# Routing counts by differences of the running sums, with 40 unread matrix products ahead of the inverse

## The edit

In `route`, the running sums get a leading column of zeros. The count of an expert is now the difference of two of their columns instead of a sum over `total`, and the sums before a column are no longer made by subtracting `total`: instead the matrix `earlier` (ones above the diagonal) becomes `less_later` (minus ones on and below it, in the order of the products), so that `before` holds the column's count of earlier partitions less its total, and is added to the running sum that includes the column. `total` is made ahead of `before`, and the scan waits for `total` alone. TensorE then makes 40 products of 128x128 by 128x512 in bf16 into a PSUM bank `unread`, and one more ahead of each of the steps 1 to 7 of the inverse; nobody reads them.

```diff
+        unread = ps("unread", [P, CH])
-        run = sb("run", [P, E_N, PAIRS])
+        run = sb("run", [P, 1 + E_N * PAIRS])
+        run_from, run_to = run[:, 0:E_N * PAIRS:PAIRS], run[:, PAIRS:1 + E_N * PAIRS:PAIRS]
...
+            def keep_busy(n):
+                for _ in range(n):
+                    nc.tensor.matmul(unread[:], k["ident_bf"][:], k["count_steps"][:, 0:CH // STEP, :],
+                                     start=True, stop=True)
             pe.wait_ge(hot_done, 1)
-            nc.tensor.matmul(before[:], k["earlier"][:], hot[:], start=True, stop=True).then_inc(counted, 1)
             nc.tensor.matmul(total[:], k["all_ones"][:], hot[:], start=True, stop=True).then_inc(counted, 1)
+            nc.tensor.matmul(before[:], k["less_later"][:], hot[:], start=True, stop=True).then_inc(counted, 1)
+            keep_busy(40)
             for m in range(PAIRS // STEP):
+                if m:
+                    keep_busy(1)
                 pe.wait_ge(rows_hot, m + 1)
...
+            nc.vector.memset(run[:, 0:1], 0.0).then_inc(zeroed, 1)
...
-            dve.wait_ge(counted, 2)
+            dve.wait_ge(counted, 1)
-            nc.vector.tensor_tensor_scan(flat(run), k["ones_row"][:], flat(total), 0.0, ALU.mult,
+            nc.vector.tensor_tensor_scan(run[:, 1:1 + E_N * PAIRS], k["ones_row"][:], flat(total), 0.0, ALU.mult,
                                          ALU.add).then_inc(small, 1)
             dve.wait_ge(small, 6)
-            nc.vector.tensor_tensor(run[:], run[:], total[:], ALU.subtract).then_inc(small, 1)
-            dve.wait_ge(small, 7)
-            nc.vector.tensor_tensor(pos[:], run[:], before[:], ALU.add).then_inc(small, 1)
-            nc.vector.tensor_reduce(count[:], total[:], AX.X, ALU.add).then_inc(small, 1)
-            dve.wait_ge(small, 9)
+            dve.wait_ge(zeroed, 1)
+            dve.wait_ge(counted, 2)
+            nc.vector.tensor_tensor(count[:], run_to, run_from, ALU.subtract).then_inc(small, 1)
+            nc.vector.tensor_tensor(flat(pos), run[:, 1:1 + E_N * PAIRS], flat(before), ALU.add).then_inc(small, 1)
+            dve.wait_ge(small, 8)
...
-        earlier = sb("earlier", [P, P], BF16)
+        less_later = sb("less_later", [P, P], BF16)
...
-                nc.gpsimd.memset(earlier[:], 1.0).then_inc(c1, 1)
+                nc.gpsimd.memset(less_later[:], -1.0).then_inc(c1, 1)
...
-                nc.gpsimd.affine_select(out=earlier[:], in_=earlier[:], compare_op=ALU.is_gt, fill=0.0, base=0,
-                                        pattern=[[1, P]], channel_multiplier=-1).then_inc(c1, 1)
+                nc.gpsimd.affine_select(out=less_later[:], in_=less_later[:], compare_op=ALU.is_ge, fill=0.0, base=0,
+                                        pattern=[[-1, P]], channel_multiplier=1).then_inc(c1, 1)
```

More of the change, by code:

```diff
@@ L1170, in route @@
         spare, pair0, wrap = sb("spare", [P, XTILES]), sb("pair0", [P, XTILES]), sb("wrap", [P, XTILES])
-        exp_done, small = sem("exp_done"), sem("small")
+        exp_done, small, zeroed = sem("exp_done"), sem("small"), sem("zeroed")
         hot_done, counted = sem("hot_done"), sem("counted")
@@ L1248, in _ @@
                                     ALU.is_gt).then_inc(small, 1)
+            dve.wait_ge(small, 9)
+            nc.vector.tensor_reduce(ntile[:], more[:], AX.X, ALU.add).then_inc(small, 1)
             dve.wait_ge(small, 10)
-            nc.vector.tensor_reduce(ntile[:], more[:], AX.X, ALU.add).then_inc(small, 1)
-            dve.wait_ge(small, 11)
             nc.vector.tensor_tensor_scan(end[:], k["ones_row"][:, 0:E_N], ntile[:], 0.0, ALU.mult,
                                          ALU.add).then_inc(small, 1)
+            dve.wait_ge(small, 11)
@@ L1254, in _ @@
+            nc.vector.tensor_tensor(shift[:], end[:], ntile[:], ALU.subtract).then_inc(small, 1)
             dve.wait_ge(small, 12)
-            nc.vector.tensor_tensor(shift[:], end[:], ntile[:], ALU.subtract).then_inc(small, 1)
+            nc.vector.scalar_tensor_tensor(out=shift[:], in0=shift[:], scalar=float(P), in1=run_from,
+                                           op0=ALU.mult, op1=ALU.subtract).then_inc(small, 1)
             dve.wait_ge(small, 13)
-            nc.vector.scalar_tensor_tensor(out=shift[:], in0=shift[:], scalar=float(P), in1=run[:, :, 0],
-                                           op0=ALU.mult, op1=ALU.subtract).then_inc(small, 1)
@@ L1260, in _ @@
-            dve.wait_ge(small, 14)
             nc.vector.tensor_tensor(pos[:], pos[:], shift[:].unsqueeze(2).broadcast_to([P, E_N, PAIRS]),
                                     ALU.add).then_inc(small, 1)
+            dve.wait_ge(small, 14)
+            nc.vector.tensor_tensor(sel[:], pos[:], hot[:], ALU.mult).then_inc(small, 1)
             dve.wait_ge(small, 15)
-            nc.vector.tensor_tensor(sel[:], pos[:], hot[:], ALU.mult).then_inc(small, 1)
+            nc.vector.tensor_reduce(slots[:], sel[:].rearrange("p e n -> p n e"), AX.X, ALU.add).then_inc(small, 1)
@@ L1265, in _ @@
             dve.wait_ge(small, 16)
-            nc.vector.tensor_reduce(slots[:], sel[:].rearrange("p e n -> p n e"), AX.X, ALU.add).then_inc(small, 1)
+            nc.vector.tensor_copy(slot[:], slots[:]).then_inc(small, 1)
             dve.wait_ge(small, 17)
-            nc.vector.tensor_copy(slot[:], slots[:]).then_inc(small, 1)
-            dve.wait_ge(small, 18)
             nc.vector.tensor_scalar(slot_tile_u[:], slot[:], 7, None, ALU.logical_shift_right).then_inc(small, 1)
             nc.vector.tensor_scalar(slot_row_u[:], slot[:], P - 1, None, ALU.bitwise_and).then_inc(small, 1)
-            dve.wait_ge(small, 20)
+            dve.wait_ge(small, 19)
@@ L1289, in _ @@
                                     ALU.is_ge).then_inc(small, 1)
+            dve.wait_ge(small, 20)
+            nc.vector.tensor_reduce(texp[:], past[:], AX.X, ALU.add).then_inc(small, 1)
             dve.wait_ge(small, 21)
-            nc.vector.tensor_reduce(texp[:], past[:], AX.X, ALU.add).then_inc(small, 1)
-            dve.wait_ge(small, 22)
             nc.vector.tensor_scalar(tile_expert[:], texp[:], float(E_N - 1), None, ALU.min).then_inc(small, 1)
@@ L1296, in _ @@
             nc.vector.tensor_scalar(wrap[:], inverse_parts[:, 1, :], float(P), None, ALU.mult).then_inc(small, 1)
+            dve.wait_ge(small, 23)
+            nc.vector.tensor_tensor(inverse[:], wrap[:], inverse_parts[:, 0, :], ALU.add).then_inc(small, 1)
             dve.wait_ge(small, 24)
-            nc.vector.tensor_tensor(inverse[:], wrap[:], inverse_parts[:, 0, :], ALU.add).then_inc(small, 1)
-            dve.wait_ge(small, 25)
             nc.vector.scalar_tensor_tensor(out=spare[:], in0=inverse[:], scalar=0.0, in1=k["spare_row"][:],
@@ L1302, in _ @@
             nc.vector.tensor_scalar(pair0[:], inverse[:], -1.0, 0.0, ALU.add, ALU.max).then_inc(small, 1)
-            dve.wait_ge(small, 27)
+            dve.wait_ge(small, 26)
             nc.vector.scalar_tensor_tensor(out=give[:], in0=inverse[:], scalar=-1.0, in1=spare[:], op0=ALU.add,
@@ L1306, in _ @@
             nc.vector.tensor_scalar(wrap[:], pair0[:], float(NT), float(NT), ALU.is_ge, ALU.mult).then_inc(small, 1)
-            dve.wait_ge(small, 29)
+            dve.wait_ge(small, 28)
             nc.vector.tensor_tensor(take[:], pair0[:], wrap[:], ALU.subtract).then_inc(small, 1)
@@ L1545, in hybrid_block @@
         put = [ctx.enter_context(nc.semaphore(f"put{i}")) for i in range(UNROLL)]
-        consts = {"ident": ident, "ident_bf": ident_bf, "mask": mask, "place": place, "earlier": earlier, "all_ones": all_ones,
+        consts = {"ident": ident, "ident_bf": ident_bf, "mask": mask, "place": place, "less_later": less_later, "all_ones": all_ones,
                   "count_up": count_up, "by_tile": by_tile, "count_up_bf": count_up_bf,
```

## What the kernel has to compute

```python
logits = xf @ router_w.T                             # xf: 4096 x 128, 8 experts
top_vals, top_idx = jax.lax.top_k(logits, 2)
gate = softmax(top_vals)
comb = zeros((N, 8)).at[arange(N)[:, None], top_idx].add(gate)
for e in range(8):
    h = gelu(xf @ w1[e].T)
    out = out + comb[:, e:e + 1] * (h @ w2[e].T)     # x = x + out
```

## The kernel as it stood

| | |
|---|---|
| time, median of 3 runs | 1635.16 us (1635.1 to 1643.4) |
| profiled execution, its own time | 1631.92 us |
| its span | 1630.2 us |
| busy: TensorE, VectorE, ScalarE, GpSimd | 84%, 67%, 53%, 44% of the span |
| granted TensorE clock, mean of the span | 0.895 of full speed |
| granted clock, 575.00 to 586.80 us (first route, the chain) | 0.50 |
| granted clock, 586.80 to 603.80 us (first route, the inverse) | 0.50 |

### One profiled run, no edit

The page is one execution under the profiler, slowest core; times in us unless marked ns, Lnnn a source line. Parts: engine busy times, 40 slices in busy tenths (PEclk is TensorE's granted clock), DMA queues, the critical chain, the costliest instruction groups (busy, mean ns, idle before and its releaser), DMA issues. The chain is left out here.

```text
span 1630.2 us, 40326 instructions
## 1 busy us (share of the span) xinstructions
PE 1362.5 (84%) x12202; PEld 749.7 (46%) x12205; DVE 1095.5 (67%) x2445; ACT 867.4 (53%) x1382; POOL 712.4 (44%) x1348
## 2 busy tenths in 40 slices
PE   3669999999998659989476899999999975789981
PEld 2323333433333638778433243333433335578871
DVE  6768998899975762222286789999899947522223
ACT  2427777777767113333243377777777740333333
POOL 6612222323222627777574132332323234477773
PEclk9759999999999559999777699999999985699996
DMA  4943222222234201111369122221222331011126
GB/s 134 318 146 115 67 72 66 68 64 70 72 107 109 76 9 49 50 51 51 92 201 318 59 72 64 70 72 57 77 64 68 89 95 50 19 52 50 50 52 166
DMA packets 146064, 143.87 MB, mean 88 GB/s; under 512 B 21136, under 2 KB 130896, under 8 KB 145744
## 3 DMA queue, kind: packets, MB, share of 16 engines
q1 hardware_dynamic: 134576, 122.71, 24.6%
q0 software_dynamic: 9216, 18.89, 4.1%
q10 hardware_dynamic: 2208, 1.51, 0.3%
HBM read 71.47 MB, written 70.78 MB: 87 GB/s over the span
## 5 line engine op out<-in xcount | busy, mean ns | idle before, releaser
L424 DVE TENSOR_REDUCE ways<-ab_ring 128x2 f32<-128x512 f32 (+2 forms) x558 | 351.6, 685 | 43.4 <-PE ab_ring L373 25.4
L424 DVE TENSOR_REDUCE ways<-aa_ring 128x2 f32<-128x512 f32 (+2 forms) x540 | 340.3, 685 | 51.4 <-PE aa_ring L373 20.6
L897 ACT ACTIVATE ab_prob<-ab_st 128x1024 f32<-128x1024 f32 (+3 forms) x384 | 294.8, 808 | 80.8 <-PE ab_st L942 76.3
L897 ACT ACTIVATE aa_prob<-aa_st 128x1024 f32<-128x1024 f32 (+3 forms) x384 | 295.0, 808 | 76.0 <-PE aa_st L942 71.5
L859 POOL TENSOR_SCALAR_AFFINE_SELECT aa_prob<-aa_prob 128x512 f32<-128x512 f32 x128 | 82.7, 646 | 296.6 <-ACT aa_prob L897 296.6
L859 POOL TENSOR_SCALAR_AFFINE_SELECT ab_prob<-ab_prob 128x512 f32<-128x512 f32 x128 | 82.5, 645 | 279.0 <-ACT ab_prob L897 279.0
L960 PE MATMUL ab_pv<-ab_prob,v 128*32 128x512 f32 (+3 forms) x1536 | 158.6, 501 | 1.5 <-POOL ab_prob L859 1.1
L960 PE MATMUL aa_pv<-aa_prob,v 128*32 128x512 f32 (+3 forms) x1536 | 158.3, 500 | 1.6 <-POOL aa_prob L859 1.1
L938 PE MATMUL aa_st<-qL,kL 48*128 48x512 bf16 (+3 forms) x768 | 133.3, 331 | 13.1 <-ACT aa_mrow L881 4.1
L938 PE MATMUL ab_st<-qL,kL 48*128 48x512 bf16 (+3 forms) x768 | 133.7, 331 | 6.6 <-ACT ab_mrow L881 4.1
L942 PE MATMUL ab_st<-qS,kS 48*128 48x512 bf16 (+3 forms) x768 | 132.1, 327 | 0.0
(11 more groups left out here) (340 smaller groups left out, 2455.5 us busy)
## 6 DMA issues: line engine op xcount, KB each, us to landing
qL<-qL_parts SPq DMA_DIRECT2D x124, 96.0 KB
kL<-kL_parts SPq DMA_DIRECT2D x124, 96.0 KB
attention_rows<-aa_oT SPq DMA_DIRECT2D x32, 256.0 KB, 2.0
attention_rows<-ab_oT SPq DMA_DIRECT2D x32, 256.0 KB, 2.1
qS<-qS_parts SPq DMA_DIRECT2D x124, 48.0 KB
kS<-kS_parts SPq DMA_DIRECT2D x124, 48.0 KB
w<-in_w SPq DMA_DIRECT2D x2, 2048.0 KB, 8.2
xnT<-attention_rows SPq DMA_DIRECT2D x8, 512.0 KB, 5.7
```

The source lines that it names most:

```text
L424: self.nc.vector.tensor_reduce(dst, src, AX.X, ALU.max).then_inc(free, 1)
L897: nc.scalar.activation(prob[u % PBUF][:, ROWG * x:ROWG * (x + 1), 0:n], st[bank][:, :, 0:n], ACT.Exp, scale=SCALE).then_inc(st_free, 1)
```

## Expected

Each route was taken as a serial stage, its inverse paced by TensorE, at full clock by VectorE. Savings of (1.5 + 4.3) x 2 = 11.6 us gave 1623.5 us, range 1617 to 1634.

## Measured

Run time stayed within half a per cent, up by 0.34%.

The kernel got slower: 1642.2 us median against 1636.97 us of the kernel before in the same rounds, ratio 1.0034 (95% interval 1.0022 to 1.0047), that is 5.6 us (3.6 to 7.7).

A forecast was written before the change was run, and what follows sets the result against it.

The forecast's parts named there:

- The chain of small operations: In each route, ahead of the inverse: a 0.69 us operation removed and the 0.68 us sum shrunk, about 1.5 us saved.
- The 40 products raise the clock: In TensorE's idle stretch before the inverse: about 10 products at 0.43 us, 30 at 0.21, ending near 586.6.
- Their late end: At the inverse's start: the 40 products end about 1.3 us after the first step is ready, mostly absorbed by three buffers.
- At the full clock a product takes 0.13 us instead of 0.264: In the inverse: a step costs 1.27 us, below VectorE's 1.63; 4.6 us saved per route, less about 0.3 for late start.
- The clock would stay up through the inverse: In the inverse: the full clock holds, as 1.00 held in the experts with TensorE busy 2.88 of 4 us.
- The strongest other way: In both routes: clock stays at 0.50, each route ends about 9 us later, 1653 us; slower was given 0.08.
- some 13 us: In the inverse: VectorE alone, beside GpSimd, would take 13.1 us for eight steps, from 3.27 us for the first two.

## Afterwards

### Why the prediction was wrong

The forecast was 11.6 us faster, 5.8 us in each of the two routes; the kernel got 5.6 us slower. The main cause: the 64 products of the inverse, with which TensorE adds up which pair sits in which slot, are paced by reading columns that lie 16 bytes apart, 0.264 us a product at a granted clock of 0.50 and 0.257 at 1.00, so the full clock bought almost nothing, while each of the seven unread products put between two steps of eight products lengthened a step from 2.1 to 2.5 us. With those seven taken out again and the 40 ahead of the inverse kept, the kernel took 0.9998 of the time before (0.9983 to 1.0013), with them 1.0034: 0.36% or 5.9 us, for 7 x 0.40 x 2 = 5.6 by the trace. What the shorter chain saved, 1.64 us per route, went for the most part into the late start of the inverse, 1.1 us.

Point by point:

- *The chain of small operations gets about 1.5 us shorter per route.* Right: 8.77 us instead of 10.41 up to the first one-hot matrix of the inverse, 1.64 saved. With only the new chain and no unread product the kernel took 0.9984 (0.997 to 0.9998) of the time before.
- *The 40 products raise the clock after about 4 us and end near 586.6.* Right: the granted clock went from 0.50 to 1.00 some 3 us after they began, and the inverse's first product started at 586.64.
- *Their late end costs about 1.3 us, which the three buffers mostly absorb.* The late start was about right, 1.1 us measured; the absorbing was not. Buffers give back a late start only if the engine that started late is faster than its feeders; TensorE was still the slowest, so the late start stayed whole: with the 40 products kept and the seven left out, the inverse started 0.85 us later after the first one-hot than before and ended 0.86 us later after it. The time of that kernel cannot be told from the time before.
- *At the full clock a product takes 0.13 us instead of 0.264, and a step 1.27.* This step failed: at 1.00 a product took 0.257 us, and a step with its unread product 2.30. It carried 4.6 us of saving per route, 4.3 of the 5.8 hoped for once the late start was taken off. I halved a duration because the clock doubles, without asking whether the clock made it. 144 columns at 1.2 GHz would be 0.12 us, so 0.264 was already more than twice what the slow clock explains, and the surplus had to have another cause. In a run with products of each form side by side, stepped columns took 0.235 us a product of 128 columns at 0.50 and 0.233 at 1.00, contiguous ones 0.103 at 0.50, and stepped weights changed next to nothing. With contiguous columns in the inverse itself a product took 0.119 us at 0.50 and 0.068 at 1.00: there the clock counts.
- *The clock would stay up through the inverse, as it had in the experts with TensorE busy 2.88 of 4 us.* It did not: it fell some 3 us into the first inverse and 6 us into the second, with TensorE busy 0.94 to 1.00 of every microsecond and a dense product in every step but the first. That cost little, since the inverse's products take the same at either clock; the unread ones between the steps took 0.40 us instead of 0.25.
- *The strongest other way: the clock stays at half, and each route ends about 9 us later.* The side was right, the reason was not: the clock rose and the loss came all the same, 2.1 us in the first route.

The Trainium skill's page "TensorE: Matmul & The Clock Gate" gives, in "Back-to-back issue gap", N / 1.2 ns as the gap of a product by itself, N being its columns, at the lower clock. For the contiguous columns that agrees (0.119 us for 144, 0.103 for 128); the stepped ones took 2.2 times that. The Trainium skill's page "Advanced Engine Details and Errata" says in "SBUF Cachelines" that memory has lines of 16 bytes, that accesses which each go to another line pay a penalty, and that two hits on a line are needed to hide it. The runs agree in the direction, 0.235 against 0.103 us, for columns 16 bytes apart; no run here tried a smaller step, so where the penalty sets in is not shown.

What stays open: no run had fast products together with the writers as they were, so whether VectorE would then have held the inverse to some 13 us, as the forecast assumed, is not shown. Nor do the runs show why the clock fell. By rows of the two profiled executions the two routes lost 2.1 and about 1.7 us, 3.8 together, at the lower edge of the measured 3.6 to 7.7 us. What the change costs beyond the routes, if anything, lies within the scatter of the stages between them.

### What to carry to other kernels

Before you count on a faster clock, compare the measured time of a product with its columns divided by the clock it ran at; if it is over twice that, as here (0.264 against 0.12 us), look at how the columns lie in memory first. Work placed in an engine's idle time is free only up to the moment its next real work is ready, and between steps of the engine that sets the pace it is never free. And a step in memory that is taken off one engine's reads is put on another's writes: giving TensorE contiguous columns made eight products of the inverse go from 2.27 to 1.16 us, and the three writers two to six times slower, and the kernel lost 0.8%.

### What the runs showed of the hardware

- Columns with a step of 16 bytes are taken in at about 1.8 ns each at either granted clock (0.264 us for 144, 0.235 for 128 at 0.50; 0.257 for 144, 0.233 for 128 at 1.00); weights with the same step cost next to nothing beside contiguous ones (0.104 against 0.103 us with contiguous columns, 0.235 against 0.228 with stepped ones, at 0.50).
- The granted clock fell from 1.00 to 0.50 in a stretch in which the profile shows TensorE busy 0.94 to 1.00 of every microsecond, with stepped products and one dense product in each step. A busy share in the profile does not tell that the clock will hold.
- Writing 576 bf16 elements per partition so that neighbours land 288 bytes apart took ScalarE 2.7 us instead of 0.78, GpSimd 3.0 instead of 1.53 and VectorE 2.6 instead of 0.44.
